# The expert stage of a routed feed-forward layer: two groups of transposes change places, and one changes its PSUM bank

## The edit

Three edits, all in the expert stage. On TensorE, the transposes of the previous tile's result now come directly behind the up-projections, with a wait for chunk 2 of `hid` (HELD + 3) in place of the wait for chunk 3 (HELD + RING). The transposes of the next tile's rows follow them, directly ahead of the down-projections, without a wait on `s_hid` of their own. The turned result goes to the bank of `ps_g[2]` in place of that of `ps_g[3]`, so the wait for DVE to have read it (`s_yout[2]`) stands ahead of chunk 2 of the next tile in place of chunk 3.

```diff
-        ps_yt = [ps[7][:, c * C:(c + 1) * C] for c in range(SUB)]
+        ps_yt = [ps_g[2][:, c * C:(c + 1) * C] for c in range(SUB)]
...
                 if c < 2:
                     pe.wait_ge(s_hid, q + HELD - 1)
+                if c == 2:
+                    pe.wait_ge(s_yout[SUB - 1], n + 1)
                 if c == 3:
                     pe.wait_ge(s_ytsb, n + 1)
-                    pe.wait_ge(s_yout[SUB - 1], n + 1)
...
                     for c in range(CHUNKS):
                         hidden(n, e, c)
-                    pe.wait_ge(s_hid, n * CHUNKS + (HELD + 3))
+                    turn_y(n, n * CHUNKS + (HELD + 3))
                     turn_rows(n + 1)
-                    turn_y(n, n * CHUNKS + (HELD + RING))
                     for pair_no in range(CHUNKS // 2):
                         down(n, e, pair_no)
```

## What the kernel has to compute

```python
x = x + conv_ref(ln_c(x), W_qkv, b_qkv, W_proj, b_proj)     # attention in dilated, shifted 8x8 windows
t = to_tokens(x); flat = ln_t(t)
probs = softmax(flat @ router_w.T)                           # 8 experts, top 2, renormalised: gates
h1 = einsum('nc,ehc->neh', flat, w1)                         # H = 682
h3 = einsum('nc,ehc->neh', flat, w3)
y  = einsum('neh,ech->nec', silu(h1) * h3, w2)
out = t + einsum('ne,nec->nc', gates, y)
```

## Where the time went without the edit

| what | value |
|---|---|
| median of 3 runs | 797.75 us (797.47 to 798.89) |
| time of the profiled execution | 797.36 us |
| its span, first to last instruction | 795.2 us |
| PE (TensorE matmuls) busy in the span | 688.0 us, 87% |
| DVE busy | 596.1 us, 75% |
| ACT busy | 393.4 us, 49% |
| POOL busy | 514.5 us, 65% |
| expert stage, first and last turned tile | 436.6 to 777.7 us |

### Profiler output for the unedited kernel

One profiled execution on the slowest core, in us unless ns is written; L12 is line 12 of the kernel. 1 busy time (PEld: TensorE's weight loads), 2 busy tenths in 40 slices (PEclk: granted clock), 3 DMA queues, 4 the chain that ended last, 5 costly groups with the idle time before them and its releaser, 6 DMA issues. The chain is left out here.

```text
span 795.2 us, 20947 instructions
## 1 busy us (share of the span) xinstructions
PE 688.0 (87%) x4891; PEld 449.3 (56%) x4891; DVE 596.1 (75%) x2019; ACT 393.4 (49%) x1024; POOL 514.5 (65%) x524
## 2 busy tenths in 40 slices
PE   2998898988898988898610999999999999999992
PEld 2776776766676666676410555555555555555551
DVE  4799969998999988899540577777777777777773
ACT  1455535555555555455311455555555555555551
POOL 3123666777677766665677377767677676767776
PEclk9999859898989989899655899999999999999997
DMA  9400000000000000000013244444344443444442
GB/s 340 169 8 9 22 21 13 17 19 20 20 20 20 22 19 17 20 18 24 23 27 72 39 45 46 45 46 45 44 46 45 46 45 44 45 46 45 45 45 15
DMA packets 83983, 34.17 MB, mean 43 GB/s; under 512 B 80427, under 2 KB 80876, under 8 KB 83436
## 3 DMA queue, kind: packets, MB, share of 16 engines
q0 software_dynamic: 27504, 10.10, 13.9%
q1 hardware_dynamic: 56444, 23.67, 11.6%
HBM read 20.19 MB, written 13.34 MB: 42 GB/s over the span
## 5 line engine op out<-in xcount | busy, mean ns | idle before, releaser
L1071 POOL DMA_INDIRECT out<-y_out,token x159 | 248.1, 1560 | 111.5 <-DVE y_out L955 77.1
L1011 POOL DMA_INDIRECT expert_rows<-rows,slot_u x144 | 147.8, 1026 | 55.2 <-issue 35.4
L502 PE MATMUL bank<-xs,w_sb 64*128 64x384 f32 x510 | 179.9, 497 | 1.4 <-ACT xs L630 0.8
L503 PE MATMUL bank<-xs,w_sb 64*128 64x384 f32 x510 | 180.2, 497 | 0.0
L973 DVE TENSOR_TENSOR hid<-gate_h,bank 128x384 f32<-128x384 f32 x255 | 141.0, 554 | 39.4 <-ACT gate_h L641 22.0
L641 ACT ACTIVATE gate_h<-bank 128x384 f32<-128x384 f32 x255 | 125.4, 492 | 53.7 <-PE bank L503 53.7
L502 PEld LDWEIGHTS bank<-xs,w_sb 64*128 64x128 f32 x510 | 92.1, 188 | 84.1 <-issue 34.8
L516 PE MATMUL bank<-hid,w_sb 128*64 128x384 f32 x612 | 110.0, 494 | 0.0
L503 PEld LDWEIGHTS bank<-xs,w_sb 64*128 64x128 f32 x510 | 92.1, 188 | 0.0
L399 PE MATMUL bank<-k_bd,qkt 128*128 128x512 f32 x144 | 91.3, 722 | 0.0
L650 ACT ACTIVATE y_odd<-bank 64x384 f32<-64x384 f32 x51 | 24.9, 487 | 101.0 <-PE bank L516 101.0
(11 more groups left out here) (129 smaller groups left out, 1330.9 us busy)
## 6 DMA issues: line engine op xcount, KB each, us to landing
xin<-expert_rows SPq DMA_DIRECT2D x51, 99.0 KB
xin<-expert_rows SPq DMA_DIRECT2D x51, 96.0 KB
w_sb<-w SPq DMA_DIRECT2D x1, 3072.0 KB, 22.3
out<-y_out,token POOLq DMA_INDIRECT x159, 3.1
out<-res_all SPq DMA_DIRECT2D x18, 128.0 KB
expert_rows<-rows,slot_u POOLq DMA_INDIRECT x144
x_all<-x_win SPq DMA_DIRECT2D x1, 1664.0 KB, 8.9
res_all<-x_res SPq DMA_DIRECT2D x1, 1664.0 KB, 12.4
```

Of the source, the lines that this page charges most:

```text
L502: pe.matmul(ps_h[c % RING], w13_sb[0:C, e, c, :], xs[0:C, :], start=True, stop=True)
L503: pe.matmul(ps_g[c % RING], w13_sb[C:2 * C, e, c, :], xs[C:2 * C, :], start=True, stop=True).then_inc(s_h, 1)
L1011: pool.indirect_dma_start(rows_dram, bass.IndirectOffsetOnAxis(ap=slot_u[:, i // 2, i % 2:i % 2 + 1], axis=0), rows[:, i // 2, i % 2, :], ...
L1071: pool.indirect_dma_start(out, bass.IndirectOffsetOnAxis(ap=token[:, c:c + 1], axis=0), y_out[:, c, :], None, compute_op=ALU.add).then_inc ...
```

## Expected

TensorE's order of work and its array-shape borders were taken to set the pace. Saving 6.4 us, less 0.4, plus 0.2, less 0.6 gave 5.6: 797.36 to 791.8, plus 0.4 for the median, 792.1; range 790.2 to 795.5.

## On the chip

Faster: a run takes 1.2% less time than it did.

The changed kernel took 787.08 us (median of 4 runs, 785.88 to 789.97), the kernel before 797.61 beside it (4 runs, 795.63 to 798.89): a ratio of 0.9875 with an interval of 0.9842 to 0.9909. The forecast was 792.1 with a range of 790.2 to 795.5, so it is faster, as forecast, but by nearly twice as much, and outside the range. The profiled execution has a span of 783.9 us and a time of 785.88, 11.5 less than that of before.

A forecast was written before the change was run, and what follows sets the result against it.

The forecast's parts named there:

- The border: On PE in each tile, one change of array shape fewer, four to three: 0.15 us saved, bounds 0.13 to 0.17.
- The rival in which the border stays: Ups to result's transposes is still a border, the tile stays at 6.64 us: 797.5, chance 0.11.
- The waits: On PE, chunk 2's wait ahead of the result's transposes costs 0.01 us a tile; chunk 3's, passed to the downs, nothing.
- The wait for chunk 2: Ahead of the result's transposes on PE, nearly all hidden: 0.01 us a tile, 0.4 in all.
- The rows' transposes later: They end 0.18 us later, at 564.73; ScalarE's copy to xs and SP's next load still fit: cost nothing.
- late loads: In an expert's first tile, PE's wait of 0.08 us for the rows' load is covered; two places, 0.2 gained in all.
- Experts' ends: Seven tiles where PE loads its next loop bound behind chunk 5 of hid: they gain nothing; otherwise 1.0 us more.
- The adds: Chunk 2 waits for DVE's read, which hangs on the previous tile's output add: few late tiles stall, 0.6 us for all.
- bound of 6.44 for two tiles' adds: Output add, next tile's read and the following chunk 2 are tied: two tiles take at least 12.87 us, 6.44 each.
- this rival: The adds bind and it gets slower: tiles up to 6.79 us if all adds are latest, 804.2; chance 0.05.
- The sum: 43 steps of 0.15 us, 6.4, less 0.4 for chunk 2, plus 0.2 late loads, less 0.6 late adds: 5.6.

The follow-up runs named there:

- two borders more: Changed kernel with its six transposes mixed, five changes of array shape a tile in place of three: 801.77 us, ratio 1.0058 to the kernel before.
- the bounds ahead: Changed kernel, but each engine loads all eight loop bounds ahead of the first expert: 797.47 us, ratio 1.0008 to the kernel before.
- the run with the silu wait: Changed kernel, rows' transposes as six of 64 array rows, first down pair waiting only for chunk 3's silu and hid chunks 0 and 1: 785.66 us, ratio 0.9862.

## Looking back

### Why the prediction was right, and where it was wrong

**The border (right).** It was to be 0.15 us a tile and to lie at the change of array shape. The tile went from 6.64 to 6.49. With bank and waits alone it stayed at 6.64, and with two borders more it went to 6.78. The load of L527 starts 0.22 before the ups' end and not 0.07. The rival in which the border stays is out. The lead is as constant as the prediction took it to be from one tile: over the 51 tiles of the profile before, it is 0.071 to 0.073 us at 151 of the 153 borders of these three kinds, and the other two are the late ones of the next paragraph.

**The waits (right in the sum, one too dear, one for a wrong reason).** The wait for chunk 2 was charged 0.01 a tile, 0.4 in all; the first result's transpose starts 0.16 behind the last ups' pass, as early as it could, so it costs nothing. The rows' transposes later cost nothing either. The 0.2 for late loads came true for a wrong reason. The row says `<-issue`, no wait that the profile shows, and the view of L485 puts one wait alone down to the load into `xin`, the one ahead of the first tile:

```profile
DMA xin<-expert_rows: 23.3, 1
```

In the late tile at 490.82 this load had landed at 488.81 and chunk 2 of hid had ended at 490.44. With the bank and waits alone, and so with the rows' transposes as early as before, both late starts are gone as well; the row of the same tile is

```profile
485.79 0.31 PEld L485 LDWEIGHTS bank<-consts,xin 128*128 128x128 f32 x3 [0.22 <-issue]
```

So they went with the bank and the waits, and what had held them is open.

**Experts' ends (right).** They were to gain nothing: 6.77 to 6.82 us before, 6.77 to 6.86 after, and with the bounds ahead 6.49. That run moved every engine's loads, so by itself it doesn't say whose load it was. The profile after does. Seven times PE waits for nothing but its own issue, 0.3 us at the longest, in the waits from 445 to 762 us:

```profile
PE bank L503 <- issue: 1.7, 7, 0.3
```

At the first of these ends PE's sequencer loads the bound from 479.77 to 480.08 and works on it until 480.37, and the first up-projection starts at 480.82. The copy to `xs` that it needs had ended 1.78 us before that, chunk 5 of hid 1.44, and ScalarE's own load starts only behind it.

**The adds (right in kind, and closer than thought).** The margin ahead of chunk 2 was to fall from 0.61 to 0.46 us. The tile of the earlier trace rows was a tight one: the median over the tiles before is 0.80. After, the median is 0.35, so it fell by 0.45 and not by 0.15. The copy of token numbers ahead of the last part got longer by 0.14 on the mean (below); the rest is not traced. A tile with a late add stalls there:

```profile
574.02 0.23 DVE L955 TENSOR_TENSOR y_out<-bank,meta 128x64 f32<-128x64 f32 x1
...
574.39 0.56 PE L503 MATMUL bank<-xs,w_sb 64*128 64x384 f32 x1 [0.20 <-DVE y_out L955]
```

Such stalls make about 0.9 us in this profile, and 0.8 to 1.0 in the other three, where 0.6 were charged. The prediction's bound of 6.44 for two tiles' adds lay only 0.05 under the tile that it forecast, so adds later by 0.1 us could already take from the gain; it let this rival begin only at 0.41, where the tile reaches the old 6.64.

**The sum (right for its stage, and the step that failed).** 5.6 us were forecast, and the expert stage gave 5.9 on the mean of three and four profiles. Some luck is in how near this is, since a gain was booked for a wrong reason and the adds cost 0.2 to 0.4 more. What failed is the step from there to the time of a run: "The profiled execution had a span of 795.2 and a time of 797.36, so it becomes 791.8. The median of the runs is 0.4 higher". It took three runs within 1.4 us, and one profile, for the kernel's time, and it took the attention stage for a constant: neither the sum nor the range has a term for it. That stage varies by up to 6.9 us from execution to execution. The kernel before ran between 789.96 and 801.92 us over 76 runs, their median 795.7, and the changed kernel between 785.88 and 792.32 over 17 runs, median 789.4. So the base was 2.1 us high, the four runs of the first comparison were another 2.4 below the changed kernel's median, and the expert stage gave 0.3 more than forecast: 4.8 of the 5.0 us between 792.1 and 787.08.

The ratios of the three comparisons are 0.9875, 0.9905 and 0.9939, and the expert stage alone gives 1 - 5.9 / 795.7 = 0.9926; the two medians over all runs give 0.992. The first interval doesn't reach it, and nothing here says why those four runs were all low; chance over four runs is what is left, and that is argued and not shown. The sentence that 0.2% can be told from no change was wrong too: with 6 to 12 runs a side the intervals here are 0.2 to 0.4% to each side.

### What to carry to other kernels

Put TensorE's work of one array shape together, transposes included: here each change of shape cost 0.15 us, and the records show it as a weight load that starts 0.07 us before the recorded end of the matmul ahead, in place of running beside it. Check first that the new order needs no later wait; here another PSUM bank made it possible, and the order without it cost 0.47 us a tile. And compare profiles stage by stage: where a stage that no edit touches differs, run both kernels again before explaining it; here the difference turned out to be the spread of that stage, and such a spread belongs into the range.

### What the runs showed of the hardware that had not been expected

The copy of token numbers on DVE, 128 x 2 of 16 bits, took 176 ns on the mean before and 223 after, with no change to it. The page's rows, first of the kernel before and then of the changed one:

```profile
L953 DVE COPY token<-meta 128x2 uint16 x156 | 27.4, 176 | 51.1 <-DMA out<-y_out,token 50.8
```

```profile
L953 DVE COPY token<-meta 128x2 uint16 x156 | 34.8, 223 | 57.5 <-DMA out<-y_out,token 57.2
```

The longer ones are those of the last part: 198 ns on the mean before and 340 after, up to 529, where the other two parts take 163 to 166. All the long ones run while POOL is in an indirect DMA, as the one of 0.37 us in the timeline of the run with the silu wait does. The copies that overlap no such DMA take 164 ns on the mean and never over 173, in both profiles; those that overlap one take 196 before and 329 after. The Trainium skill, SBUF — State Buffer, Terms, has a port pair that DVE and GpSimd share as an exclusive lock. These rows would fit it, but no run here took GpSimd away, so it isn't shown.

The border's cost was the same at four changes of shape: 64\*128 to 128\*128 and back, 64\*128 to 128\*64 and 128\*128 to 128\*64, 0.15 us each. The fifth, from the downs back to the ups, was never taken away, and its cost is not measured. The Trainium skill, TensorEngine Tiling (Array Packing), Key Properties, has the rule that a change of tiling mode drains the array, without a figure; these runs give one.
